# A decoder layer in fp32: how row statistics, norm scalars, a clamp, an operand split and the order of steps are placed on the engines

**Profile.** One profiled execution on the slowest core, in us unless ns is written; L12 is line 12 of the kernel. 1 busy time (PEld: TensorE's weight loads), 2 busy tenths in 40 slices (PEclk: granted clock), 3 DMA queues, 4 the chain that ended last, 5 costly groups with the idle time before them and its releaser, 6 DMA issues.

```text
span 645.7 us, 8051 instructions
## 1 busy us (share of the span) xinstructions
PE 549.5 (85%) x2658; PEld 388.7 (60%) x2658; DVE 524.5 (81%) x935; ACT 312.7 (48%) x508; POOL 23.9 (4%) x39
## 2 busy tenths in 40 slices
PE   3997572279999997789999998789999998799995
PEld 2442331166455776777454767677454767689995
DVE  5999998958998579977999579978999679994433
ACT  4426203237555337736564327745664417753231
POOL 1000000001000000001000000001000000000000
PEclk9999696569999998899999998899999998899999
DMA  8999100010020000020001000011001000000000
GB/s 315 383 358 366 60 1 0 0 34 33 0 62 4 2 32 1 1 67 33 0 17 48 1 16 16 1 65 34 1 3 62 1 3 30 0 33 2 17 17 35
DMA packets 11886, 34.72 MB, mean 54 GB/s; under 512 B 912, under 2 KB 912, under 8 KB 11664
## 3 DMA queue, kind: packets, MB, share of 16 engines
q1 hardware_dynamic: 11856, 34.37, 14.9%
HBM read 30.18 MB, written 12.85 MB: 67 GB/s over the span
## 4 chain that ended last, share of the span: by engine, by line
PE 40%; DVE 35%; issue 15%; ACT 7%; DVEq 1%; DMA 1%; POOL 0%; ACTq 0%; SPq 0%; POOLq 0%
PE gu L467 14%; PE dacc L390 9%; PE bank L376 6%; PE bank L443 6%; PE bank L365 4%; DVE t_slot L668 4%; DVE t_otile L848 2%; DVE t_st L789 2%; DVE t_slot L732 2%; DVE t_stats L641 2%; DVE t_pmax L711 2%; DVE t_slot L740 2%; DVE t_slot L796 2%; DVE t_st L735 2%; DVE t_gap L714 1%
## 5 line engine op out<-in xcount | busy, mean ns | idle before, releaser
L467 PE MATMUL gu<-t_z4h,t_gate 128*128 128x256 f32 x352 | 99.4, 312 | 21.5 <-DVE t_h L830 19.4
L467 PE MATMUL gu<-t_z4l,t_gate 128*128 128x256 f32 x352 | 92.4, 293 | 0.0
L467 PE MATMUL gu<-t_z4h,t_up 128*128 128x256 f32 x352 | 90.3, 288 | 0.0
L467 PE MATMUL gu<-t_z4l,t_up 128*128 128x256 f32 x352 | 90.0, 287 | 0.0
L467 PEld LDWEIGHTS gu<-t_z4h,t_gate 128*128 128x128 f32 x352 | 71.0, 202 | 29.7 <-DVE t_h L830 23.1
L597 ACT ACTIVATE t_silu<-gu,t_fsc 128x256 f32<-128x256 f32 x88 | 41.2, 477 | 91.3 <-PE gu L467 91.0
L390 PE MATMUL dacc<-t_down,t_hh 128*128 128x512 f32 x176 | 73.6, 418 | 5.7 <-DVE t_hl L684 5.7
L489 ACT ACT_TABLE_LOAD x57 | 73.1, 1283 | 1.7 <-PEq L912 0.7
L467 PEld LDWEIGHTS gu<-t_z4l,t_gate 128*128 128x128 f32 x352 | 71.0, 202 | 3.4 <-issue 2.2
L390 PE MATMUL dacc<-t_down,t_hl 128*128 128x512 f32 x176 | 71.7, 407 | 0.0
L830 DVE SCALAR_TENSOR_TENSOR t_h<-gu,t_fsc,t_silu 128x256 f32<-128x256 f32 x88 | 41.8, 477 | 36.4 <-ACT t_silu L597 36.0
(11 more groups left out here) (102 smaller groups left out, 897.3 us busy)
## 6 DMA issues: line engine op xcount, KB each, us to landing
t_xres<-in_x SPq DMA_DIRECT2D x8, 512.0 KB, 3.6
t_mixv<-in_ctx_t SPq DMA_DIRECT2D x4, 1024.0 KB, 5.3
out<-t_otile SPq DMA_DIRECT2D x16, 256.0 KB, 2.1
gate_words<-in_gate_t SPq DMA_DIRECT2D x1, 2816.0 KB, 17.7
up_words<-in_up_t SPq DMA_DIRECT2D x1, 2816.0 KB, 24.0
t_gate<-gate_words SPq DMA_DIRECT2D x1, 2816.0 KB, 16.2
down_words<-in_down_t SPq DMA_DIRECT2D x1, 2816.0 KB, 23.3
t_up<-up_words SPq DMA_DIRECT2D x1, 2816.0 KB, 23.8
```

The costliest lines, as they stand in the source:

```text
L467: last = pe.matmul(gu[u % 2][:, side, :], as_read(w[:, k, i * P:(i + 1) * P], exact), as_read(part[:, k, hf * HALF:(hf + 1) * HALF], exact ...
```

**Timings so far.**

| | before |
|---|---|
| median of 3 runs | 647.29 us |
| profiled execution, its own time | 647.78 us |
| its span | 645.7 us |
| TensorE (PE) busy | 549.5 us, 85% |
| VectorE (DVE) busy | 524.5 us, 81% |
| ScalarE (ACT) busy | 312.7 us, 48% |
| GpSimd (POOL) busy | 23.9 us, 4% |
| mean granted TensorE clock | 0.937 of full speed |
| table loads of ScalarE (L489) | 57, 1283 ns each |
| share of the chain that ended last | PE 40%, DVE 35%, issue 15%, ACT 7% |
| of it, weight test on VectorE (L848) | 2% |

**Reference program.**

```python
# x, ctx_2048: (4, 512, 512); weights 512x512, FFN inner size 1408
def _layernorm(x, axis=-1, eps=1e-05):
    m = jnp.mean(x, axis=axis, keepdims=True)
    v = jnp.var(x, axis=axis, keepdims=True)
    return (x - m) / jnp.sqrt(v + eps)

# RWKV time mixing; _wkv is the stabilized recurrence over T
xk = x * tm_k + xs * (1.0 - tm_k)       # xs: x moved by one token; xv, xr alike
k, v = xk @ Wk.T, xv @ Wv.T
r = jax.nn.sigmoid(xr @ Wr.T)
wkv = _wkv(time_decay, time_first, k, v)
rwkv = r * (layernorm(wkv) * ln_g + ln_b)
attn = rwkv @ Wo.T

x = x + attn(_layernorm(x))
x = x + _wkv2(w, u, _layernorm(x), ctx_2048)
g, up = h @ gate_w.T * gate_s, h @ up_w.T * up_s        # h = _layernorm(x)
x = x + (silu(g) * up) @ down_w.T * down_s              # gate_w, up_w, down_w are -1, 0, 1
```

**Patch.**

1. Every engine gets lists of its own (first row, loop body, last FFN) in place of the shared ones; steps are cut finer (mixk0 to mixk3, den/nv/num in place of back, and so on). The loop body's list for ScalarE changes between the Exp/Ln and the Silu/Tanh steps 12 times, where the shared one does 16 times.
2. Halves 4 to 7 of the norms (x1, xf) no longer use bn_stats. The residual add on VectorE also accumulates the row sum; GpSimd scales it to a bias; ScalarE sums the squares with an accumulator; GpSimd finishes. All small [128x2] norm scalars (veps, nmr) are GpSimd's.
3. The clamp of `gap + nw` at 0 moves from a VectorE tensor_scalar to a ScalarE ReLU.
4. The split into high and low takes two units at once (128x512), with four buffers in place of three; silu is written straight into `h`.
5. The weight test of row 0 moves from 33 bitwise operations on VectorE to 6 accumulating copies on ScalarE over the low 16-bit halves.

```diff
+    EPSILON, NEGATE, MINUS_HALF, TO_BIAS, TO_MEAN = range(5)
+    SMALL = (EPS, -1.0, -0.5, -(512 ** -1.5), -1.0 / 512)
...
-        silu, h = sb("silu", 2, HALF), sb("h", 3, HALF)
-        hh, hl = sb("hh", 3, HALF, dt=F32R), sb("hl", 3, HALF, dt=F32R)
+        h = sb("h", 4, HALF)
+        hh, hl = sb("hh", 4, HALF, dt=F32R), sb("hl", 4, HALF, dt=F32R)
...
         # gpsimd
-                    pool.tensor_tensor(rstd[:, half(k)], veps[:, half(k)], mhalf[:, half(k)], ALU.pow).then_inc(rstd_done, 1)
+                if s.startswith("nb"):
+                    need(pool, x1_done if k < 6 else xf_done, b, half_end(k))
+                    pool.tensor_tensor(nbias[:, half(k)], sums[:, half(k)], small[:, TO_BIAS, half(k)], ALU.mult).then_inc(nbias_done, 1)
+                    pool.tensor_tensor(nmean[:, half(k)], sums[:, half(k)], small[:, TO_MEAN, half(k)], ALU.mult).then_inc(nmean_done, 1)
+                elif s.startswith("rn"):
...
+                        need(pool, var_done, b, (k - 3) * HB)
+                        pool.tensor_tensor(veps[:, half(k)], var[:, half(k)], small[:, EPSILON, half(k)], ALU.add).then_inc(veps_done, 1)
...
+                    pool.tensor_tensor(rstd[:, half(k)], veps[:, half(k)], small[:, MINUS_HALF, half(k)], ALU.pow).then_inc(rstd_done, 1)
...
+                    pool.tensor_tensor(nmr[:, half(k)], nmean[:, half(k)], rstd[:, half(k)], ALU.mult).then_inc(nmr_done, 1)
...
         # scalar
-                act.activation(hh[:, u % 3, :], h[:, u % 3, :], ACT.Copy).then_inc(hh_done, 1)
+                act.activation(pair(hh, p), pair(h, p), ACT.Copy).then_inc(hh_done, 1)
...
+                elif s.startswith("sq"):
+                    k = int(s[2:])
+                    rows = xres if k < 6 else xf
+                    need(act, nbias_done, b, k - 3)
+                    for t in range(TB)[half(k)]:
+                        act.activation(z[:, t, :], rows[:, t, :], ACT.Square, scale=D ** -0.5, bias=nbias[:, t:t + 1],
+                                       accum_out=var[:, t:t + 1]).then_inc(var_done, 1)
...
+                    act.activation(sl[:, 0, :], gap[:, :], ACT.Relu, bias=nw[:, c:c + 1]).then_inc(over_done, 1)
...
+                    act.activation(spill[:, 0:some], low, ACT.Copy, accum_out=low_sums[:, n:n + 1]).then_inc(bits_done, 1)
...
         # vector
-                dve.tensor_scalar(veps[:, half(k)], mv[:, half(k), 1], EPS, None, ALU.add).then_inc(veps_done, 1)
...
-                dve.scalar_tensor_tensor(out=nmr[:, half(k)], in0=mv[:, half(k), 0], scalar=-1.0, in1=rstd[:, half(k)],
-                                         op0=ALU.mult, op1=ALU.mult).then_inc(nmr_done, 1)
...
-                dve.tensor_tensor(hl[:, u % 3, :], h[:, u % 3, :], hh[:, u % 3, :].bitcast(F32),
-                                  ALU.subtract).then_inc(hl_done, 1)
+                dve.tensor_tensor(pair(hl, p), pair(h, p), pair(hh, p).bitcast(F32), ALU.subtract).then_inc(hl_done, 1)
...
-                    dve.tensor_scalar(sl[:, 0, :], gap[:, :], nw[:, c:c + 1], 0.0, ALU.add, ALU.max).then_inc(arg_done, 1)
...
-                    dve.tensor_tensor(xres[:, t, :], bank[t][:, :], xres[:, t, :], ALU.add).then_inc(x1_done, 1)
-                    need(dve, x1_done, b, t + 1)
-                    token_stats(t, xres[:, t, :])
-                    if t % HB == HB - 1:
-                        measure(b, 4 + t // HB)
+                    dve.scalar_tensor_tensor(out=xres[:, t, :], in0=bank[use("wo", t) % NB][:, :], scalar=1.0, in1=xres[:, t, :],
+                                             op0=ALU.mult, op1=ALU.add, accum_out=sums[:, t:t + 1]).then_inc(x1_done, 1)
...
-                        dve.tensor_scalar(low_bits[:, n % 2, :], words, F32R_LOST, None,
-                                              ALU.bitwise_and).then_inc(bits_done, 1)
-                            dve.tensor_tensor(low_bits[:, n % 2, :], low_bits[:, n % 2, :], words,
-                                              ALU.bitwise_or).then_inc(bits_done, 1)
```

More of the change, by code:

```diff
@@ L82, in decoder_layer @@
[L82 to L87, removed]
+    FFN_KINDS = ("up", "silu", "prod", "rest", "high", "down", "out")
+    LATE = ("xf_2", "xf_3", "nb7", "sq7", "rn7", "norm7", "turn4_1", "z4_1_0", "z4_1_1")
@@ new lines, in kind @@
+    def kind(s):
+        return s.rstrip("0123456789")
+    PE_FIRST = """
+        turn1 k0 v0 k1 v1 k2 v2 k3 v3 r0 r1 r2 r3 turn2 return2 wo turn3 y turn4_0 flag
+        """.split()
+    PE_BODY = """
+        up0 up1 up2 up3 up4 turn4_1 up5 turn1 down0 up6 k0 v0 k1 v1 k2 v2 k3 v3 r0 r1 r2 r3 down1 up7
+        turn2 down2 up8 up9 return2 down3 wo down4 down5 down6 down7 turn3 up10 up11 up12 up13 down8
+        down9 down10 up14 up15 up16 up17 down11 down12 down13 down14 up18 down15 up19 up20 y up21 down16
+        down17 down18 down19 turn4_0 down20 down21
+        """.split()
@@ new lines, in decoder_layer @@
+    ACT_LAST = """
+        silu0 silu1 high0 silu2 sq7 silu3 silu4 silu5 norm7 high1 high2 silu6 silu7 silu8 silu9 z4_1_0
+        z4_1_1 high3 silu10 silu11 high4 high5 silu12 silu13 silu14 silu15 high6 high7 silu16 silu17
+        high8 silu18 silu19 silu20 silu21 high9 high10
+        """.split()
+    DVE_FIRST = """
+        stat1_0 stat1_1 norm0 norm1 mixk0 mixk1 mixk2 mixk3 mixv0 mixv1 mixv2 mixv3 front0 mixr0 mixr1
+        mixr2 mixr3 front1 nv0 den0 num0 nv1 part0 den1 num1 fin0 part1 front2 fin1 nv2 front3 den2 num2
+        part2 nv3 den3 num3 part3 fin2 fin3 stat2_0 stat2_1 norm2 norm3 rw0 rw1 rw2 rw3 x1_0 x1_1 x1_2
+        x1_3 norm4 norm5 xfront0 xfront1 xin0 xden0 xnum0 xin1 xpart0 xden1 xnum1 xpart1 xfin0 xfront2
+        xfin1 xin2 xfront3 xden2 xnum2 xin3 xpart2 xden3 xnum3 xpart3 xfin2 xfin3 xf_0 xf_1 weigh norm6
+        flag z4_0_0 z4_0_1
+        """.split()
@@ new lines, in decoder_layer @@
+    DVE_LAST = """
+        prod0 xf_2 xf_3 prod1 rest0 prod2 prod3 norm7 prod4 prod5 rest1 prod6 prod7 rest2 z4_1_0 prod8
+        z4_1_1 prod9 rest3 prod10 prod11 rest4 prod12 prod13 rest5 prod14 out0 out1 rest6 prod15 prod16
+        prod17 rest7 prod18 prod19 rest8 prod20 rest9 prod21 rest10 out2 out3
+        """.split()
+    POOL_FIRST = """
+        rn0 rn1 rn2 rn3 nb4 nb5 rn4 rn5 nb6 rn6
+        """.split()
+    POOL_BODY = """
+        nb7 rn7 rn0 rn1 rn2 rn3 nb4 rn4 nb5 rn5 nb6 rn6
+        """.split()
@@ L90, in decoder_layer @@
+    POOL_LAST = """
+        nb7 rn7
+        """.split()
+    SP_FIRST = """
+        ctxload
+        """.split()
+    SP_BODY = """
+        xload0 xload1 ctxload out0 out1 out2 out3
+        """.split()
+    SP_LAST = """
+        out0 out1 out2 out3
+        """.split()
     uses = []
-    for s in EARLY + LATE:
+    for s in [s for s in PE_BODY if s not in LATE] + [s for s in PE_BODY if s in LATE]:
         if s in ("turn1", "turn2", "return2", "wo", "turn3", "y"):
@@ L95, in decoder_layer @@
             uses += [(s, j) for j in range(C // 2)]
[L96 to L99, removed]
+        elif kind(s) in ("k", "v", "r"):
+            uses.append((kind(s), int(s[1:])))
     USES = len(uses)
@@ L244, in need_drained, with run_first, run_rest @@
             need(eng, s, b if n >= NB else b - 1, k)
-        def run_first(step):
-            for s in FIRST_ORDER:
+        def run_first(step, orders):
+            for s in orders[0]:
                 step(s, 0, None)
-        def run_rest(eng, step):
+        def run_rest(eng, step, orders):
             with eng.Fori(1, B) as b:
-                for s in BODY:
+                for s in orders[1]:
                     if s in LATE:
                         step(s, b - 1, None)
-                    else:
-                        step(s, b, b - 1)
-            for s in F_STEPS:
+                    elif kind(s) in FFN_KINDS:
+                        step(s, None, b - 1)
+                    else:
+                        step(s, b, None)
+            for s in orders[2]:
                 if s in LATE:
@@ L263, in run_rest, with run @@
                     step(s, None, B - 1)
-        def run(eng, step):
-            run_first(step)
-            run_rest(eng, step)
+        def run(eng, step, orders):
+            run_first(step, orders)
+            run_rest(eng, step, orders)
         block = ctx.enter_context(nc.Block())
@@ L314, in step @@
             def step(s, b, f):
-                if s in ("xf_2", "xf_3") and not isinstance(b, int):
-                    load_x(b + 1, int(s == "xf_3"))
-                if s == "back3":
+                if s in ("xload0", "xload1"):
+                    load_x(b, int(s[-1]))
+                elif s == "ctxload":
                     load_ctx(b)
[L320 to L328, removed]
+                elif kind(s) == "out":
+                    n = int(s[3:])
+                    need(sp, o_done, f, n + 1)
+                    dst = out[f, :, :] if isinstance(f, int) else out[bass.ds(f, 1), :, :].rearrange("a t d -> (a t) d")
```

(125 more changed lines are left out.)

288 lines of the change are left out of this document (133 added, 155 removed).

**Outcome.** New time over old: 0.9511, so faster.

The changed kernel takes 615.73 us (median of 4 runs, 614.92 to 616.2) against 647.56 us for the kernel before (median of 4 runs). The ratio is 0.9511, 95% interval 0.9491 to 0.9531: 31.8 us less.

The account below looks back on a forecast made before the run. VectorE and TensorE were taken to share the limit, with TensorE starving in the recurrences. From 647.3 us, 24 for the rounds and 10 for row 0 came off, giving 613 us, range 597 to 636.

Parts of the forecast that it names:

- The sum: Whole kernel: 647.3 us less 24 for the rounds and 10 for row 0 gives 613 us.
- The rounds: Three loop rounds: VectorE sheds about 12.5 us in each, of which 8 count, 24 us in all.
- the step that failed: Loop rounds: shed VectorE work shortens a round only where TensorE starves, counted as 8 us of the 12.5.
- a helper: Loop rounds: finer lists fill the holes where TensorE starves with FFN units; no size of its own.
- Row 0: First row: VectorE limits nearly throughout; 6 us from the weight test, 4 us from statistics and clamps.
- The last FFN: Final FFN: it is TensorE's alone, so the gain is nothing to 2 us.
- The rival: Norms at x1 and xf: longer chain's hops lie open, 4 us a half step, 655 us; slower has 0.06.
- ScalarE's room: Each round: ScalarE gains about 8 us, loses 4 table loads and half the high copies; at 48% busy it copes.

**Why the prediction was right, and where it was not.**

**The measured outcome.** The kernel gained 31.8 us (ratio 0.9511), of which 25.9 lie in the three rounds of the loop. The main cause is the order of steps that each engine got for itself, together with the split that takes two units at once. With the statistics of x1 and xf and the clamp on VectorE, the kernel took 639.6 us with the shared list in the loop and in the last FFN and 624.9 with the new lists: 14.7 us. Moving statistics and clamp off VectorE is worth 9.2 us more (624.9 to 615.7), and only with the new lists: under the shared list it costs 24.7 us (639.6 to 664.3, against 646.1 for the kernel before in those runs). The remaining 7.6 us (647.2 for the kernel before beside that run, to 639.6) belong to the weight test, the new lists of row 0 and GpSimd's norm scalars together.

**The sum.** Forecast was 613 us, in 597 to 636; measured 615.7. Three terms made it up: the rounds, row 0 and the last FFN.

**The rounds.** The forecast let VectorE shed 12.5 us a round and counted 8 of them, 24 in all, because finer lists would fill the holes in which TensorE starves. The traces show 10.9 us shed and 25.9 gained in all. The size was right by luck, as the reason was not: the step that failed is the one that made the gain a share of VectorE's shed work, about two thirds of it. With statistics and clamp put back (7.5 us a round of VectorE's time) under the new lists, a round was only 2.7 us longer, about a third. The new lists with the paired split took 5.3 us off a round (145.3 to 140.0) while VectorE shed only 1.4 by them. The gain came first from where the steps stand, which the forecast had only as a helper and not as a term. That the holes would be filled did happen: TensorE's idle time in the rounds fell from 33.0 to 16.8 us. But this is 16.2 us of the 25.9. The other 9.7 are busy time of TensorE for the same matmuls, at a granted clock of 0.97 before and 0.98 after, a term that the forecast did not have.

**Row 0.** Forecast 10 us (6 for the weight test, 4 for statistics and clamps), on the ground that VectorE is the limit nearly throughout; measured 5.2. That ground failed: from 60 to 90 us VectorE shed 18 of its 29 us, and the Wo projection that starts there began only 5.7 us earlier (77.08 to 71.41). The weight test put back alone cost 3.0 us (4.5 by the ratios to the kernel before), less than the forecast: its share of the chain was 2%, 13 us, but 18 of its 33 operations lay beneath the Wo projection, which ends no sooner without them. With statistics and clamps put back on VectorE, Wo began 0.9 to 2.1 us later (72.26 and 73.47 in two kernels with the same row 0); of what was put back only the clamps stand ahead of Wo. The statistics stand behind it and lost about a microsecond when moved: from the end of Wo to the first FFN matmul it took 43.3 us before, 43.0 to 43.6 in the four kernels with moved statistics and the new lists of row 0, and 42.0 to 42.1 in the three that have these lists and the statistics on VectorE. From the start of the last add of x1 to the end of the normalisation the path grew from 3.3 us (93.99 to 97.30) to 4.7 (87.62 to 92.34). The clock adds noise here: the same 32 matmuls of Wo in row 0 took 13.97 us at a granted clock of 1.00 in one of these kernels, 15.38 at 0.91 before and 16.18 at 0.86 after.

**The last FFN.** Forecast nothing to 2 us, measured 0.4.

**The rival.** The forecast named the longer chain of a norm (VectorE, GpSimd, ScalarE, GpSimd, VectorE) as the way to lose, at 655 us, and gave slower a chance of 0.06. Its price does not add up as written: 4 us a half, four halves and three rounds are 48 us, and 613 + 48 is 661. The mechanism is real: under the shared list moving the statistics alone cost 22.9 us, 7.6 a round (641.4 to 664.3, the clamp on ScalarE in both). At one half of xf the time from the second add to the normalisation grew from 2.2 us before (276.18 to 278.39) to 4.6, with VectorE idle for 3.9 of it. VectorE's waits for GpSimd's scalars were 47.8 us in all in that kernel, against 19.4 with the statistics on VectorE and the same list: 28.4 more, about what the kernel lost. In the changed kernel these waits are 20.9 us, because its lists put FFN steps into the gap; there the same move adds only 10.3 us of them.

**ScalarE's room.** The forecast said ScalarE could carry the added work. It could, at 56% busy; but its time is not free: four more table loads a round, 15.4 us in all, cost 4.3 us (5.1 by the ratios). As the new lists save four loads a round, this is a part of what they bring. ScalarE's table loads take 1283 ns each in this trace. The Trainium skill, "ScalarE: Activation LUTs", section "What ACT_TABLE_LOAD costs", gives the same 1283 ns, and adds a drain of about 1380 ns to each change of set. Here the time around a change shows no such drain, in ScalarE's timeline after:

```profile
224.21 1.39 ACT L677 ACTIVATE t_slot<-t_slot,t_lower 128x512 f32<-128x512 f32 x2
225.61 1.28 ACT L580 ACT_TABLE_LOAD   x1
226.91 0.47 ACT L697 ACTIVATE t_h<-gu,t_fsc 128x256 f32<-128x256 f32 x1
```

The Exps end at 225.60, the load starts at 225.61 and ends at 226.89, and the Silu starts at 226.91: the change costs 1.3 us, and the measurement decides.

**What stays open.** The effect of the lists, 14.7 us with the work on VectorE, contains the pairing of the split, and was not taken apart between TensorE's, VectorE's and ScalarE's order. An estimate for the pairing: it saves VectorE 1.4 us a round, worth about a third, and ScalarE 1.9 (88 high copies of 414 ns became 44 of 627), worth about 0.28 of its time by the added table loads; together 1 us of the 5.3 a round. What pairing does to the waits is not in this estimate, and no run has it alone. The 24.7 us that the moved work cost under the shared list hold for the places that the squares got there; other places may cost less. The kernel with shared list and work on VectorE was still 1.1% faster than before; the weight test (3.0 to 4.5 us), the new lists of row 0, the fourth buffer and GpSimd's scalars are in it and were not parted. How much of TensorE's 9.7 us comes from the granted clock was not tested.

**What to carry to other kernels.**

Work that is moved off a busy engine leaves as busy time and comes back as a chain: count the hops and what stands in each engine's order behind them, and decide with the move which independent steps go into the gap. Here the same move cost 24.7 us in one order and gained 9.2 us in another. An operation's share of the inferred chain can overstate what it is worth: here 2% of the chain, 13 us, was worth 3.0 to 4.5, because 18 of 33 operations ran while TensorE was full with Wo. Look at what runs above an operation in the timeline.

**What was not expected of the hardware.**

Small operations on GpSimd are quick beside pow: the means for [128x2] products and sums are 197 to 313 ns, against 707 for pow. Reading an accumulator adds 82 ns on VectorE and 188 ns on ScalarE. Two FFN low parts done as one 128x512 operation take 687 ns in place of 2 x 418.
